# Product-key memory on eight cores: one more dense section, one fetched group fewer, one block to a unit

## What was changed

The last third of the tokens of the last head, which was fetched, becomes a dense section. So there are 18 dense sections (288 units) and 6 fetched groups (258 blocks). The blocks are spread by a formula over the units from number 27 to the fourth before the end: before, 301 blocks over 242 units, so about every fourth unit had two; now 258 blocks over the 258 units 27 to 284, one in each. The selection of a fetched group is spread over the units up to its pairs, so with 43 units to a group where there were about 34 it is spread thinner. The list of jobs, results and keys stays at 24. The gather's table in HBM loses one head.

```diff
-FETCHED_HEADS, LAST_FETCHED = 2, 1
-FETCHED = [(h, c) for h in range(FETCHED_HEADS) for c in range(NU)] + [(H - 1, c) for c in range(NU - LAST_FETCHED, NU)]
-DENSE = [(h, c) for h in range(FETCHED_HEADS, H) for c in range(NU) if (h, c) not in FETCHED]
-SECTIONS, H_DENSE, ROW_HEADS = len(DENSE), H - FETCHED_HEADS, FETCHED_HEADS + 1
+FETCHED_HEADS = 2
+FETCHED = [(h, c) for h in range(FETCHED_HEADS) for c in range(NU)]
+DENSE = [(h, c) for h in range(FETCHED_HEADS, H) for c in range(NU)]
+SECTIONS, H_DENSE, ROW_HEADS = len(DENSE), H - FETCHED_HEADS, FETCHED_HEADS
...
-    o["rows"] = c(np.concatenate([by_head[:FETCHED_HEADS], by_head[H - 1:]]).reshape(ROW_HEADS * NK * NK, 2 * D))
+    o["rows"] = c(by_head[:FETCHED_HEADS].reshape(ROW_HEADS * NK * NK, 2 * D))
```

## The program it belongs to

```python
sim = einsum('pbnhd,pkhd->pbnhk', q, pk_keys)          # 2 halves x 64 keys
scores, idx = top_k(sim, 16)
index = idx[0][..., :, None] + 64 * idx[1][..., None, :]
score = scores[0][..., :, None] + scores[1][..., None, :]
final_scores, pk_idx = top_k(score, 16)
w = softmax(final_scores)
ind = take_along_axis(index, pk_idx) + 4096 * head
k = einsum('bnhk,bnhkd->bnhd', w, keys_table[ind])
v = einsum('bnhk,bnhkd->bnhd', w, values_table[ind])
# then causal attention of q = x @ Wq with k and v, and @ Wo
```

## Where the time went without the edit

| what | value |
|---|---|
| time, median of 3 runs | 982.96 us (981.11 to 991.93) |
| the profiled execution's own time | 974.16 us |
| its span (slowest core, core 4) | 972.4 us |
| median span of cores 0 to 3 / 4 to 7 | 936.4 / 970.0 us, granted clock 0.962 / 0.960 |
| busy share of the span | PE 87%, DVE 76%, PEld 62%, ACT 53%, POOL 42% |
| dense units, first and last table product | 272 units, 191.6 to 772.8 us |
| blocks, first and last | 301, 259.1 to 768.9 us |
| VectorE's thresholding of a unit (L1554) | 861 ns, 272 times, 234.0 us |
| GpSimd's gather of a block (L1095) | 979 ns, 301 times, 294.6 us |
| busy in 350 to 400 us | PE 48.07, DVE 44.79, ACT 27.78, POOL 28.93 of 50 us |
| busy in 400 to 450 us | PE 44.63, DVE 40.84, ACT 23.44, POOL 29.80 of 50 us |

### One profiled run, no edit

How to read it: one execution, slowest core, us unless ns; L and a number is a source line. 1 busy time by engine, 2 the same in 40 slices (tenths; PEclk the granted TensorE clock), 3 DMA queues, 4 the chain that set the end, 5 groups by cost and what they waited for, 6 DMA issues and landing times. The chain is left out here.

```text
span 972.4 us, 15367 instructions; the slowest of 8 cores (931.7 to 972.4 us)
## 1 busy us (share of the span) xinstructions
PE 842.1 (87%) x4649; PEld 602.9 (62%) x4649; DVE 740.2 (76%) x2694; ACT 513.5 (53%) x1277; POOL 407.8 (42%) x443
## 2 busy tenths in 40 slices
PE   6699867787878799989999899999998868888886
PEld 3468734554555566656666566666766557777776
DVE  1667867699997797987998799896744358877885
ACT  1328623654534355645545455545654467777775
POOL 7417721000464565665665565565663011111110
PEclk9789997899999899998999999999998979999999
DMA  9600000002112211131113111311111000000000
GB/s 209 182 1 2 1 1 0 1 1 88 33 44 98 66 39 42 43 126 33 42 41 130 38 39 42 125 44 36 44 44 28 1 13 2 1 1 1 1 1 12
DMA packets 14772, 41.25 MB, mean 42 GB/s; under 512 B 7180, under 2 KB 7342, under 8 KB 13796
## 3 DMA queue, kind: packets, MB, share of 16 engines
q0 software_dynamic: 11168, 22.35, 9.0%
q1 hardware_dynamic: 3524, 17.93, 5.9%
HBM read 39.99 MB, written 0.26 MB: 41 GB/s over the span
## 5 line engine op out<-in xcount | busy, mean ns | idle before, releaser
L1095 POOL DMA_INDIRECT memory_sb_fetched<-in_rows_dram,memory_sb_f_index x301 | 294.6, 979 | 301.4 <-PE memory_psKV L1189 116.3
L1215 PE MATMUL memory_psKV<-memory_sb_ww,kept_sb_table 128*128 128x342 f32 x1088 | 419.7, 476 | 0.0
L1554 DVE SCALAR_TENSOR_TENSOR memory_sb_ww<-memory_psS,memory_sb_ww 128x684 f32<-128x684 f32 x272 | 234.0, 861 | 72.6 <-ACT memory_sb_ww L1326 64.6
L1326 ACT ACTIVATE memory_sb_ww<-memory_psS 128x684 f32<-128x684 f32 x272 | 201.5, 749 | 157.5 <-PE memory_psS L1149 111.1
L1215 PEld LDWEIGHTS memory_psKV<-memory_sb_ww,kept_sb_table 128*128 128x128 f32 x1088 | 180.7, 194 | 19.8
L1149 PE MATMUL memory_psS<-memory_sb_stack,kept_sb_sel 128*128 128x342 f16 x544 | 125.9, 314 | 25.3 <-DVE memory_sb_ww L1554 23.0
L1189 PEld LDWEIGHTS memory_psKV<-memory_sb_f_w,memory_sb_fetched 128*128 128x128 f32 x602 | 107.3, 194 | 49.5 <-issue 3.2
L1149 PEld LDWEIGHTS memory_psS<-memory_sb_stack,kept_sb_sel 128*128 128x128 f16 x544 | 48.0, 100 | 91.8 <-DVE memory_sb_ww L1554 42.5
L1849 DVE TENSOR_TENSOR attn_sb_ex_lo<-attn_psB,attn_sb_ex_hi 114x342 fp32r<-114x342 f32 x144 | 63.3, 452 | 26.7 <-ACT attn_sb_ex_hi L1828 24.4
L1189 PE MATMUL memory_psKV<-memory_sb_f_w,memory_sb_fetched 128*128 128x8 f32 x602 | 83.4, 225 | 0.0
L1828 ACT CAST attn_sb_ex_hi<-attn_psB 114x342 fp32r<-114x342 f32 x144 | 58.1, 408 | 45.0 <-PE attn_psB L1769 43.7
(11 more groups left out here) (326 smaller groups left out, 1443.3 us busy)
## 6 DMA issues: line engine op xcount, KB each, us to landing
kept_sb_table<-in_table_dram SPq DMA_DIRECT2D x6, 2048.0 KB
memory_sb_fetched<-in_rows_dram,memory_sb_f_index POOLq DMA_INDIRECT x301
front_sb_xt<-in_x_dram SPq DMA_DIRECT2D x4, 544.0 KB, 13.6
kept_sb_table<-in_w_dram SPq DMA_DIRECT2D x2, 512.0 KB, 18.2
front_sb_wsp<-in_L_tok_W_dram SPq DMA_DIRECT2D x1, 630.0 KB
front_sb_hid_apart<-in_w_dram POOLq DMA_DIRECT2D x1, 512.0 KB, 14.6
kept_sb_table<-in_wq_dram SPq DMA_DIRECT2D x2, 256.0 KB, 22.9
kept_sb_pkeys<-in_pkeys_dram POOLq DMA_DIRECT2D x1, 512.0 KB, 21.2
```

The costliest lines, as they stand in the source:

```text
L1095: v.indirect_dma_start(fetched[:, n % RING, :], None, t["rows"], bass.IndirectOffsetOnAxis(f_index[:, g % 2, b:b + 1], 0)).then_inc(s_fetc ...
L1215: mm = pe.matmul(psKV[:, 0:C3], tab[:, h % 2, kt, :], ww[:, m % WW, k, :], start=False, stop=(kt == KT - 1))
L1326: act.activation(ww[:, m % WW, :, :], bank(m), ACT.Exp).then_inc(s_exp, 1)
L1554: v.scalar_tensor_tensor(ww[:, m % WW, :, :], bank(m), -SHIFT, ww[:, m % WW, :, :], ALU.is_ge, ALU.mult).then_inc(s_weight, 1)
```

## Forecast, written ahead of the run

The prediction took the memory stage as one chain of units led by TensorE, VectorE close behind. Added work of +14 us less 5 us of TensorE's waits for VectorE gave +9 us: 992 us, range 981 to 1002 us.

## Timing with the edit

New time over old: 0.966, so faster.

The kernel after takes 952.08 us (median of 4 runs, 950.6 to 955.27), the kernel before 982.04 us beside it; ratio 0.966, 95% interval 0.955 to 0.976. That is 30 us faster, where 9 us slower was forecast. The profiled execution took 950.6 us.

What follows compares the result with a forecast made beforehand.

Steps and rivals of the forecast that it cites:

- TensorE leads, VectorE close behind, an added unit moves the end: Memory part from 259 us: TensorE 48.07, VectorE 44.79 us busy of 50; one chain of units, nothing hides an added unit.
- The 2.10 us for a unit: Memory stage with blocks, from 259 us on: 245 units take about 514 us, 2.10 us each.
- Gathers were not limiting, and fewer of them bring nothing: GpSimd's gathers in the memory stage: said not to limit the kernel, so issuing fewer was given no saving.
- The sum for TensorE: Memory stage: 16 units +22.9 us, a boundary about +1, 43 blocks fewer -9.9, so +14; less 5 us of VectorE waits.
- The sum for VectorE: Memory stage: thresholdings +13.8 us, dense selection about +10, fetched selection about -15, so +9 us over more units.
- The way to the other side: Even units with one block and thinner selection give back most of TensorE's 23.4 us waits: +14 - 20 = -6 us, 977 us.

## Review

### Why the prediction was wrong

It forecast 992 us, and the kernel takes 952 us. The main cause of the outcome: the kernel before issued 1.25 row gathers from GpSimd to each dense unit, and at that rate TensorE's semaphore updates came microseconds late, again and again, on the four cores of one die (cores 4 to 7), so that these cores stood about 33 us behind the others (median of ten runs: 967.0 against 934.1 us); the kernel after issues one gather to a unit, and the lag is gone (median of four runs: 943.5 against 945.2 us). Four changed kernels show it. With every fifth gather left out and nothing else changed, the kernel before took 941.6 us in place of 977.9. With 64 gathers added to the kernel after, whose rows nobody reads, it took 1008.2 us in place of about 952. With its gathers and blocks put at 1.25 to a unit again it took 978.7 us. With 64 plain loads of the same size in place of the added gathers it took 952.2 us.

Step by step:

- **"TensorE leads, VectorE close behind, an added unit moves the end": right for die 0, not for the cores that set the time.** The stage took 538.9 us on core 0 and 581.0 us on core 4. The 2.10 us for a unit came from core 4 and was taken for work; by the trace of core 0 the whole stage averages 1.98 us a unit. The difference was idle time with the releaser "remote" on ScalarE (28.3 and 21.3 us in its two largest rows). The medians of the dies, 936.4 and 970.0 us at granted clocks of 0.962 and 0.960, stood in the profile: nearly equal clocks and the same program, 34 us apart, is a stall with a cause, and what it costs can be given back.
- **"Gathers were not limiting, and fewer of them bring nothing": this step failed.** It put the gathers at nothing and gave no reason. GpSimd did have idle time, but that does not show what a gather does to another engine's semaphores. Taking 60 of 301 gathers away was worth 36 us.
- **The sum for TensorE, +14 us of work less 5 us of waits, +9 us: its result was about right on cores without the lag, both of its terms were too small.** Core 0's stage grew from 538.9 to 549.3 us, +10.4 us, and its span from 936.5 to 942.0 us, with a stage that began 5 us earlier. The idle time of its matmuls behind VectorE fell from 10.2 to 2.6 us, 7.6 us and not 5. So the rest of the stage grew by 18 us and not 14: a section of the kernel after, behind the first, takes 29.5 us (547.3 us between the first and the last thresholding, less 45.5 us of the first section, by 17), where 16 units of 1.43 us, one boundary and 16 blocks of 0.23 us make 27.6 us. The two errors nearly cancel, which is luck.
- **The sum for VectorE, +9 us: too large.** Its busy time went from 740.2 us to 742.6 us between the two profiled cores. The thresholdings rose by 248.1 - 234.0 = 14.1 us as forecast (13.8), so the rest of its work fell by 11.7 us, where the selection that went, less the dense one that came, was put at 5.
- **The way to the other side was named, with the wrong reason and a price too small.** It saw units without stalls from fewer double blocks and a thinner selection, 977 us. Those stalls are the waits for VectorE, on all cores; they shrank as that sentence says, by 7.6 us on core 0 and not by 20, and paid for only a part of the added section. The stalls that decided were those of the gathers, on half of the cores.

So the ledger of the slowest die, by the medians of its cores: 967.0 us before, 33 us of lag gone, about 11 us of added stage (934.1 to 945.2 us on the other die), which gives 945 us; measured 943.5 us.

What stays open is by what path a gather holds up TensorE's updates, why on one die only, and whether the recording of the profile has a part in it: every run whose cores are told apart was recorded, and none was made without. Two things speak for such a part. In all seven traces, late exps of ScalarE (starts over 0.5 us behind the end of their sums on TensorE and of ScalarE's work ahead) stand on one die alone, and it is the die whose traces lack semaphore records: die 1 in six of them, die 0 in that of the kernel after. The kernels with the lag are also those that lack most: some 2,570 to 3,870 landing records on each core of that die, by the counts of the other die, against 1,600 to 2,580 in the kernels without it. Against it stands that the kernel with fewer gathers lost records too (7,811 updates on core 4, 9,861 on core 0), as did the one with plain loads, and neither had a lag, so lost records alone do not make it. The cause found here, the rate of the gathers, thus holds for recorded runs; for others it is not shown.

### What to carry to other kernels

Compare the cores before costing a change: where cores run the same program at the same granted clock and some are over 1% longer, take the durations from the short ones, and price the lag of the long ones as a term of its own that a change may remove or add. A gather from GpSimd that hides behind everything in the chain of waits can still cost on another engine; spreading 258 of them over the stage instead of four fifths of it was worth 27 us here (978.7 and 952.1 us), and plain loads from SyncE's queue had no such price. Idle time with a releaser that is no engine and no DMA is a question to ask, not noise; and where a trace lacks records on just the cores that lag, the recording itself is a suspect until a run without it is timed.

### What the runs showed of the hardware that was not expected

- TensorE's semaphore updates can be recorded, and seen by the engines that wait, microseconds after the modelled ends of its matmuls (sums that end at 433.50 us, ScalarE's start at 436.54 us; in another stall 289.58 us and 293.85 us), while the next matmuls in its queue are recorded as running on and VectorE's own updates come in time. Whether the update or the matmul's true end is late, the trace does not tell.
- It depends steeply on the rate of GpSimd's gathers on eight cores: 1.0 to a unit of about 1.9 us, no lag beyond a few microseconds; 1.25 to a unit, 23 to 66 us between the medians of the dies, over all runs. The kernel after with 64 extra gathers, full or half in size, took 1008.2 and 1017.2 us.
- It struck cores 4 to 7 in all runs of the kernels with 1.25 gathers to a unit whose cores are told apart. Die 0 did the same gathers at the same rate at no visible cost. In the profiled run of the kernel after, the few late updates were on cores 0 to 3.
